# Cross attention on one core: the value tail computed at all columns in both halves, and a row block of a prepared weight moved to a later piece

**Profiler page.** One profiled execution on the slowest core, in us unless ns is written; L12 is line 12 of the kernel. 1 busy time (PEld: TensorE's weight loads), 2 busy tenths in 40 slices (PEclk: granted clock), 3 DMA queues, 4 the chain that ended last, 5 costly groups with the idle time before them and its releaser, 6 DMA issues.

```text
span 1857.8 us, 42311 instructions
## 1 busy us (share of the span) xinstructions
PE 1820.1 (98%) x17536; PEld 730.9 (39%) x17536; DVE 1336.7 (72%) x1705; ACT 1189.1 (64%) x2344; POOL 379.6 (20%) x475
## 2 busy tenths in 40 slices
PE   8999999999999999999999999999999999999997
PEld 3333343433344343443434434344334443344432
DVE  5878777787767867777777777767777777777861
ACT  1277666666666666666666666666666666666674
POOL 5112212212112211122211211122222212211000
PEclk9999999999999999999999999999999999999988
DMA  8556344353445444464443644436344453343300
GB/s 229 89 90 160 73 77 98 72 153 76 85 88 139 87 91 92 75 155 89 83 91 72 167 75 80 87 73 171 71 76 88 75 161 75 75 101 67 84 17 24
DMA packets 99761, 178.00 MB, mean 96 GB/s; under 512 B 42853, under 2 KB 71062, under 8 KB 95826
## 3 DMA queue, kind: packets, MB, share of 16 engines
q1 hardware_dynamic: 78578, 133.89, 37.3%
q0 software_dynamic: 18976, 40.10, 6.8%
q10 hardware_dynamic: 2016, 1.31, 0.2%
HBM read 117.57 MB, written 48.82 MB: 90 GB/s over the span
## 4 chain that ended last, share of the span: by engine, by line
PE 94%; DVE 4%; DMA 1%; issue 1%; ACT 0%; SPq 0%; POOLq 0%; POOL 0%; DVEq 0%
PE pv_bank L775 26%; PE max_bank L711 22%; PE work_bank L553 12%; PE work_bank L586 11%; PE exp_bank L759 10%; PE work_bank L609 3%; PE work_bank L564 3%; PE max_bank L722 2%; DVE tile_max L1045 2%; DVE tile_max L1038 1%; PE exp_bank L763 1%; PE work_bank L593 1%; PE work_bank L576 1%; PE work_bank L620 1%; DMA ctxt<-in_ctx_t 0%
## 5 line engine op out<-in xcount | busy, mean ns | idle before, releaser
L947 ACT ACTIVATE probs<-exp_bank 128x512 f32<-128x512 f32 x1896 | 995.7, 599 | 453.4 <-PE exp_bank L759 442.7
L1045 DVE TENSOR_REDUCE tile_max<-max_bank 128x2 f32<-128x1024 f32 x632 | 774.1, 1225 | 393.3 <-PE max_bank L711 388.5
L711 PE MATMUL max_bank<-k_stack,q_stack 48*128 48x512 f32 x1896 | 562.8, 466 | 14.4 <-DVE tile_max L1045 11.7
L775 PE MATMUL pv_bank<-probs,v_ones 128*17 128x512 f32 x3840 | 517.5, 603 | 0.1
L1047 DVE TENSOR_REDUCE tile_max<-max_bank 128x1 f32<-128x512 f32 x632 | 430.1, 680 | 0.0
L759 PE MATMUL exp_bank<-q_stack,k_stack 50*128 50x512 f32 x1896 | 411.5, 402 | 1.2 <-ACT probs L947 1.2
L711 PEld LDWEIGHTS max_bank<-k_stack,q_stack 48*128 48x128 f32 x1896 | 234.8, 185 | 411.1 <-issue 253.8
L553 PE MATMUL work_bank<-ctxt,wk 128*32 128x400 f32 x2528 | 253.5, 506 | 7.9 <-DMA wk<-in_w_k 5.6
L759 PEld LDWEIGHTS exp_bank<-q_stack,k_stack 50*128 50x128 f32 x1896 | 238.1, 188 | 41.5 <-ACT probs L947 31.0
L586 PE MATMUL work_bank<-wv,ctxt 128*32 128x320 f32 x3040 | 246.9, 434 | 0.0
L1246 POOL DMA_DIRECT2D sums<-o_sum x39 | 27.4, 703 | 666.0 <-ACT o_sum L887 666.0
(11 more groups left out here) (119 smaller groups left out, 858.5 us busy)
## 6 DMA issues: line engine op xcount, KB each, us to landing
k_stack<-scratch_k SPq DMA_DIRECT2D x234, 200.0 KB, 6.7
scratch_k<-k_parts SPq DMA_DIRECT2D x80, 400.0 KB, 4.7
ctxt<-in_ctx_t POOLq DMA_DIRECT2D x28, 800.0 KB, 11.3
q_stack<-scratch_q SPq DMA_DIRECT2D x240, 64.0 KB, 2.3
scratch_q<-q_parts SPq DMA_DIRECT2D x80, 128.0 KB, 5.6
r_wide<-scratch_r POOLq DMA_DIRECT2D x39, 256.0 KB, 5.2
xres<-in_x SPq DMA_DIRECT2D x8, 640.0 KB, 6.7
out<-xres SPq DMA_DIRECT2D x32, 160.0 KB, 2.0
```

Of the source, the lines that this page charges most:

```text
L711: nc.tensor.matmul(round_place(n, r)[:, k, :], exact(q_stack[stack, slot, c, t * 128:(t + 1) * 128]), exact(k_stack[stack, slot, c, chunk ...
L775: last = nc.tensor.matmul(pv_bank[h * 32:h * 32 + VW, :], v_ones[:, v_slot(b, kt), head * VW:(head + 1) * VW], p, start=(kt == 0), stop=(k ...
L947: nc.scalar.activation(dst, exp_place(group_no, at), ACT.Exp, scale=SCALE).then_inc(probs_ready, 1)
L1045: nc.vector.reduce_max(flat[:, at:at + 2], place[:, 0:2, :], AX.X).then_inc(max_taken, 1)
```

**Old kernel.**

| | before |
|---|---|
| median of 3 runs | 1859.6 us (1859.29 to 1860.03) |
| profiled execution, its own time | 1859.6 us |
| span of the profiled execution | 1857.8 us |
| granted TensorE clock | 0.992 |
| PE busy | 1820.1 us (98%) |
| DVE busy | 1336.7 us (72%) |
| ACT busy | 1189.1 us (64%) |
| POOL busy | 379.6 us (20%) |
| chain that ended last | PE 94%, DVE 4%, DMA 1%, issue 1% |
| of it PE L593, the value tail | 1% |

**Reference program.**

```python
q = split(hidden_states @ w_q)               # 8 x 20 x 512 x 16
k = split(text @ w_k); v = split(text @ w_v) # 8 x 20 x 1593 x 16
out_text = softmax(q @ k.T / sqrt(16)) @ v
k_ip = split(ip_h @ w_k_ip); v_ip = split(ip_h @ w_v_ip)   # 8 tokens
out_ip = softmax(q @ k_ip.T / sqrt(16) + mask_ip) @ v_ip
out = (out_text + out_ip) @ w_out + b_out + hidden_states
```

**Modification.** Both halves of the value tail are now computed at all 320 columns, from `wv` in its stored order; before, each half computed only the 160 columns of its own heads. ScalarE's two copies pick the 160 columns of their half out of the 320, and are as many and as large as before. Of the prepared weight, the first 64 rows (two strips of 32 rows) move from the piece `WA` to the piece `WB`, and their copy by ScalarE becomes one of its own: `WA` has one copy of 64 rows in place of 128, and `WB` has two copies in place of one.

```diff
--- before.py
+++ after.py
@@ -586,13 +586,11 @@
                             last = nc.tensor.matmul(place[at:at + rows, 0:D], ctxt[:, ct, key:key + rows], wv[:, ct, :],
                                                     start=(ct == 0), stop=(ct == CT - 1))
                     else:
-
-                        for side in range(SIDES):
+                        for odd in range(2):
                             for at, rows in strips(TAILV):
-                                key, row = FULL * 128 + at, side * TAIL + at
-                                last = nc.tensor.matmul(place[row:row + rows, 0:D // SIDES].rearrange("p (g n) -> p g n", g=NG),
-                                                        ctxt[:, ct, key:key + rows],
-                                                        wv[:, ct, :].rearrange("p (g s n) -> p s g n", g=NG, s=SIDES)[:, side, :, :],
+                                key = FULL * 128 + at
+                                last = nc.tensor.matmul(place[odd * TAIL + at:odd * TAIL + at + rows, 0:D],
+                                                        ctxt[:, ct, key:key + rows], wv[:, ct, :],
                                                         start=(ct == 0), stop=(ct == CT - 1))
                 if ct_range[-1] == CT - 1:
                     last.then_inc(work_full, 1)
@@ -673,14 +671,16 @@
                 elif kind == "WA":
                     pe.wait_ge(vip_ready, b + 1)
                     pe.wait_ge(wout_loaded, 48)
-                    for m in range(2):
-                        for at, rows in strips(64):
-                            row = m * 64 + at
-                            last_mm = nc.tensor.matmul(work_bank[row:row + rows, 0:D],
-                                                       vip_own[:, m, :, :].rearrange("p h t -> p (h t)")[:, at:at + rows],
-                                                       wout[:, m, :], start=True, stop=True)
+                    for at, rows in strips(64):
+                        last_mm = nc.tensor.matmul(work_bank[64 + at:64 + at + rows, 0:D],
+                                                   vip_own[:, 1, :, :].rearrange("p h t -> p (h t)")[:, at:at + rows],
+                                                   wout[:, 1, :], start=True, stop=True)
                     last_mm.then_inc(work_full, 1)
                 elif kind == "WB":
+                    for at, rows in strips(64):
+                        nc.tensor.matmul(work_bank[at:at + rows, 0:D],
+                                         vip_own[:, 0, :, :].rearrange("p h t -> p (h t)")[:, at:at + rows],
+                                         wout[:, 0, :], start=True, stop=True)
                     nc.tensor.matmul(work_bank[64:96, 0:D], vip_own[0:64, 2, 0:GH, :].rearrange("p h t -> p (h t)"),
                                      wout[0:64, 2, :], start=True, stop=True).then_inc(work_full, 1)
 
@@ -906,15 +906,15 @@
                     old_b, old_t = (before // FULL, before % FULL) if t < FULL else (b - 1, FULL)
                     act.wait_ge(pv_done, (old_b * NG + NG - 1) * KT + old_t + 1)
                 v = v_ones[:, v_slot(b, t), :].rearrange("p (h d) -> p h d", d=VW)
+                w = place[:, 0:D].rearrange("p (h d) -> p h d", d=DH)
                 if t < FULL:
-                    w = place[:, 0:D].rearrange("p (h d) -> p h d", d=DH)
                     copy(v[:, :, 0:DH], w[:, :, :]).then_inc(work_empty, 1)
                 else:
                     v = v.rearrange("p (g s c) d -> p g s c d", s=SIDES, c=GH // SIDES)
-                    w = place[:, 0:D // SIDES].rearrange("p (g c d) -> p g c d", g=NG, d=DH)
+                    w = w.rearrange("p (g s c) d -> p g s c d", s=SIDES, c=GH // SIDES)
                     for side in range(SIDES):
                         rows = slice(side * TAIL, side * TAIL + TAILV)
-                        last = copy(v[rows, :, side, :, 0:DH], w[rows, :, :, :])
+                        last = copy(v[rows, :, side, :, 0:DH], w[rows, :, side, :, :])
                     last.then_inc(work_empty, 1)
 
             def negative_copy(group_no, number, first_group):
@@ -1007,9 +1007,10 @@
                             v_copy(b + (piece[1] < V_EARLY), piece[1], number)
                         elif kind == "WA":
                             act.wait_ge(work_full, number + 1)
-                            copy(wout[:, 3, :], work_bank[:, 0:D]).then_inc(work_empty, 1)
+                            copy(wout[64:128, 3, :], work_bank[64:128, 0:D]).then_inc(work_empty, 1)
                         elif kind == "WB":
                             act.wait_ge(work_full, number + 1)
+                            copy(wout[0:64, 3, :], work_bank[0:64, 0:D])
                             copy(wout[64:96, 2, :], work_bank[64:96, 0:D]).then_inc(work_empty, 1)
 
             batches(body)
```

**Forecast.** The prediction took TensorE to bound the kernel where the change acts. It summed 1859.6 + 8.3 (tail) + 0.3 (ScalarE's copy), with nothing for the prepared weight, to 1868.2 us, range 1866.2 to 1870.0 us.

**After the run.** Change in run time: +0.59%.

| | before | after |
|---|---|---|
| median of 8 runs | 1859.3 us (1857.31 to 1860.03) | 1870.1 us (1863.87 to 1875.44) |
| span of the profiled execution | 1857.8 us | 1864.0 us |
| granted TensorE clock in it | 0.992 | 0.996 |
| PE busy | 1820.1 us | 1826.1 us |
| ACT busy | 1189.1 us | 1193.0 us |

The ratio after to before is 1.0059, 95% interval 1.0041 to 1.0077, so the change costs 7.6 to 14.3 us. The forecast was 1868.2 us, between 1866.2 and 1870.0 us: the direction is right and the time lies just above the range. The executions of the changed kernel differ, and their granted clock with them: of 33 that were profiled, the slowest took 1879.2 us at a mean clock of 0.989 and the fastest 1863.6 us at 0.996. So the two spans alone don't give the cost of the change.

What follows compares the result with a forecast made beforehand.

Steps and rivals of the forecast that it cites:

- TensorE bounds the kernel at both places: Where the change acts, TensorE was taken as the bound, making up 94% of the chain that ended last.
- The tail costs 8.3 us: Value tail: doubling matmul columns from 160 to 320 adds 0.94 to 1.08 us a batch, 7.5 to 8.6 us over 8.
- The rival that later waits for ScalarE and VectorE would eat it: Same group, after the tail: longer tail only eats later buffer waits; about 1860.5 us, chance 0.05 for within 0.2%.
- The moved weight rows cost TensorE nothing: Prepared weight's two pieces: four and six instructions take the same as eight and two, strips running beside each other; 0 us.
- ScalarE's extra copy costs 0.3 us: One more ScalarE copy a batch, about 0.43 us, 3.4 us in all, of which 0.3 us reaches the end.
- The sum: Whole kernel: 1859.6 us before, plus 8.3 us for the tail and 0.3 us for ScalarE's copy, gives 1868.2 us.

**Why the prediction was right on the tail and wrong on the sum.**

**TensorE bounds the kernel at both places: right.** It makes up 94% of the chain that ended last before and after, and both added pieces of work stand on it.

**The tail costs 8.3 us: right.** The forecast priced the doubled columns from an ordinary value piece, 0.94 to 1.08 us a batch. The chain shows the tail at 2.29 us after and 1.22 us before, 1.07 us more, of which 1.02 us is left at the end of the group, 8 x 1.03 = 8.2 us with the spread of the batches. With the tail's change alone the kernel took 7.7 us more than before (1865.0 against 1857.29 us, an interval of 3.5 to 11.0 us). The rival that later waits for ScalarE and VectorE would eat it falls: VectorE's 1.24 us behind the tail simply moved with it, and only 0.05 us of 1.07 came back.

**The moved weight rows cost TensorE nothing: wrong, and this is the step that failed.** Before, one piece of the weight had eight matmul instructions in four strips of output rows and the next had two in one strip, and the forecast took it from their nearly equal times, 0.65 and 0.66 us, that four and six would take the same again, since strips run beside each other. That is true of the four, which took 0.54 us as the eight had. The six are four with a contraction over 128 rows (their height) and two with one over 64, and these two kinds run one behind the other: 0.53 us and then 0.65 us on the chain that ended last, where there had been only the 0.65 us. It costs 0.53 us a batch, 4.2 us in all; with the moved rows alone the kernel took 4.1 us more than before (by the interval -0.4 to 7.6 us, so the time alone doesn't show it), and its trace shows a step of 0.51 to 0.54 us in the third group of every batch from the second to the seventh, and at most 0.02 us in their other groups. With the third product computed over 128 rows the piece took 0.54 us instead of 1.18 us; with all three over 64 rows it took 0.67 us. So neither the number of products nor the low height does it, but the change of height inside the piece. The trace of before held the warning. It lists the two pieces as 128*32 and 64*32, and on the chain they differ, 0.54 us for the eight instructions and 0.65 us for the two. The forecast compared starts in the timeline (0.65 and 0.66 us to the next group), and these hid it: in the second batch the eight start 0.18 us ahead of the end of the group before them, and the two 0.07 us.

The Trainium skill's page "TensorEngine Tiling (Array Packing)", section "Key Properties", says that a change of the tiling mode, not just of the tile, drains TensorE. These traces agree: with the moved rows alone, the weight load of the 64-row product started 0.64 us after the 128-row matmuls ahead of it (400.22 against 399.58 us), after 0.52 us without a weight load, while with all three over 64 rows the same product added 0.01 us to the chain for each of its two instructions.

**ScalarE's extra copy costs 0.3 us: it cost nothing that the traces show.** Where it could be read by itself, in the kernel with all three products over 64 rows, it delays the exponentials of one visit by 0.26 us, and they have caught up in the next.

**The sum.** The main cause of the slower kernel is the tail's doubled columns, 8.2 us, and the rest is the moved rows, 4.2 us. Together 12.4 us, where 8.6 us was forecast. The measured median of 1870.1 us lies 10.8 us above before (by the interval 7.6 to 14.3 us), so it holds 12.4 us and holds 8.6 us as well; it is the steps in the traces of the two changes made one at a time that tell the missing 4.2 us, not the median. That the median lies only 0.1 us above the range is luck: the steps alone would give 1859.3 + 12.4 = 1871.7 us. The range, 1866.2 to 1870.0 us, was also narrower than the spread of the changed kernel's runs, 1863.87 to 1875.44 us.

**What to carry to other kernels.**

Before small matmuls of TensorE are counted as free because they write other strips, compare their forms in the profile: products with contractions over 128 and over 64 rows stood one behind the other here, 1.18 us against 0.54 us with equal heights. A piece of a given height belongs with others of that height. Bringing a short one to the height of its neighbours took the 0.65 us away in a kernel that computed it from other operands; a kernel that does so with right values was not run. On an engine that makes up 94% of the chain, doubled columns are paid in full: 160 columns more in each of four contraction steps, for both halves, cost 1.07 us a batch.

**What the runs showed of the hardware.**

- f32 products of 32 output rows and 320 columns with a contraction over 128 rows, four of them before and two after, each in a strip of its own, took the same 0.54 us on the chain behind matmuls of the same height. Two strips fewer saved nothing.
- A piece of 64-row products behind matmuls of 128 rows of contraction took 0.65 us with one product and 0.67 us with three, where a piece of 128-row products in the same place took 0.54 us. So the change itself costs an estimated 0.11 to 0.13 us. It was paid before the change too; what the moved rows added is the lost overlap, 0.53 us.
- TensorE's granted clock fell to its lower level, 1.2 GHz, for single stretches, most of them in the last batch, where TensorE has fewer side pieces, and in some executions in the first. From 1760 to 1780 us it was 0.69 before, 0.91 after and 1.00 with all three products over 64 rows; TensorE had been busy for 16.69, 18.11 and 17.13 of the 20 us ahead. Such stretches moved the last batch of the two profiled executions by 5.7 us against each other, nearly half of the 12.4 us that the change costs. Which execution gets one was not settled.
